# Products of the recurrence and their transposes over the whole 128 by 128 array

## The edit

Every product of "qkT", "S0", "score" and "recur" becomes one over 128 rows and 128 columns. q, k and v of a chunk now lie side by side in one tile of 192 columns per chunk, so that a transpose can take 128 columns (q with k, k with v), of which the result rows 0 to 63 are read. The transposed tile `qkT` and the state `S_bf` get 128 rows, and their rows 64 to 127 hold zeros; the state has zero columns too. `kvs` has 64 more columns of zeros for the last chunk. The product for the state takes k beside v as its weights, and its rows 64 to 127 aren't read. The results are read and written as before. GpSimd writes the zeros once, in the new stage "zeros". One sum of VectorE ("TD", number 3) moves from position 37 to 35.

```diff
--- before.py
+++ after.py
@@ -107,6 +107,7 @@
     slots[10] = [("gates_1", 0)]
     slots[12] = [("kvs_v", 0)]
     slots[16] = [("kvs_k", 0)]
+    slots[18] = [("zeros", 0)]
     for i in range(16):
         slots[max(4, 3 + 2 * i)].append(("px_sq", i))
         slots[5 + 2 * i].append(("px", i))
@@ -121,7 +122,7 @@
     slots[42] += [("px_scale", 1)]
     slots[43] += [("S0", 0)]
     slots[44] += [("res_load", 0), ("res_load", 1)]
-    for n, pos in enumerate((34, 34, 35, 37, 39, 44)):
+    for n, pos in enumerate((34, 34, 35, 35, 39, 44)):
         slots[pos].append(("TD", (0, 1, n)))
     slots[45].append(("SD_early", (0, 1)))
     slots[46].append(("SD_early", (0, 2)))
@@ -210,14 +211,13 @@
         m5 = [sb(f"m5_{i}", [128, 512], F32) for i in range(2)]
         wa = sb("wa", [128, NDC * WC], BF16)
         wo = sb("wo", [M + 1, D], BF16)
-        kv = sb("kv", [128, HCH * 128], BF16)
-        kvs = sb("kvs", [128, HCH * 128], BF16)
+        qkv = sb("qkv", [128, HCH * 192], BF16)
+        kvs = sb("kvs", [128, HCH * 128 + 64], BF16)
         kvp = sb("kvp", [128, NCH * 128], BF16)
-        qtk = sb("qtk", [128, HCH * 64], BF16)
-        qkT = sb("qkT", [M, HCH * 256], BF16)
+        qkT = sb("qkT", [128, HCH * 256], BF16)
         outsa = sb("outsa", [M + 1, NH], BF16)
         pt = [sb(f"pt{i}", [128, 128], BF16) for i in range(2)]
-        S_bf = [sb(f"S_bf{i}", [M, M], BF16) for i in range(2)]
+        S_bf = [sb(f"S_bf{i}", [128, 128], BF16) for i in range(2)]
         sg_all = sb("sg_all", [128, 3 * 512], F32)
         xr = [sb(f"xr{i}", [128, D], F32) for i in range(2)]
         con = sb("con", [128, NCST], F32)
@@ -338,6 +338,7 @@
         pool_prs = sem("pool_prs")
         pool_pe = sem("pool_pe")
         pool_res = sem("pool_res")
+        pool_zero = sem("pool_zero")
 
         def x_tile(i):
 
@@ -641,10 +642,9 @@
                 elif stage == "qkT":
                     c = i % 8
                     pe.wait_ge(dve_kvg, i + 1)
-                    pe.transpose(out=ps.bitcast(BF16)[0:M, 0:128], in_=qtk[:, c * 64:(c + 1) * 64],
-                                 identity=idb)
-                    pe.transpose(out=ps.bitcast(BF16)[0:M, 128:256],
-                                 in_=kv[:, c * 128:c * 128 + 64],
+                    pe.transpose(out=ps.bitcast(BF16)[:, 0:128],
+                                 in_=qkv[:, c * 192:c * 192 + 128], identity=idb)
+                    pe.transpose(out=ps.bitcast(BF16)[:, 128:256], in_=qkv[:, c * 192 + 64:(c + 1) * 192],
                                  identity=idb).then_inc(pe_qkT, 1)
 
                 elif stage == "px":
@@ -665,13 +665,15 @@
                 elif stage == "S0":
                     pe.wait_ge(dve_kvp, 2)
                     for cc in range(NCH):
-                        mm = pe.matmul(out=ps[0:M, 0:M], lhsT=kvp[:, cc * 128:cc * 128 + 64],
+                        mm = pe.matmul(out=ps[:, 0:M], lhsT=kvp[:, cc * 128:(cc + 1) * 128],
                                        rhs=kvp[:, cc * 128 + 64:(cc + 1) * 128],
                                        start=(cc == 0), stop=(cc == NCH - 1))
                     mm.then_inc(pe_S0, 1)
 
                 elif stage == "score":
                     c = i % 8
+                    if i == 0:
+                        pe.wait_ge(pool_zero, 4)
                     pe.wait_ge(act_qkT, i + 1)
                     pe.matmul(out=ps[:, 0:128], lhsT=qkT[:, c * 256 + 128:(c + 1) * 256],
                               rhs=qkT[:, c * 256:c * 256 + 128],
@@ -686,11 +688,12 @@
                         pe.wait_ge(dve_S0, 1)
                     else:
                         pe.wait_ge(dve_state, i)
-                    v_c = kvs[:, c * 128 + 64:(c + 1) * 128]
-                    pe.matmul(out=ps[0:M, 0:128], lhsT=v_c, rhs=pt[i % 2][:], start=True, stop=False)
-                    pe.matmul(out=ps[0:M, 0:128], lhsT=S_bf[i % 2][:],
+                    pe.matmul(out=ps[:, 0:128], lhsT=kvs[:, c * 128 + 64:(c + 1) * 128 + 64], rhs=pt[i % 2][:],
+                              start=True, stop=False)
+                    pe.matmul(out=ps[:, 0:128], lhsT=S_bf[i % 2][:],
                               rhs=qkT[:, c * 256:c * 256 + 128], start=False, stop=True)
-                    pe.matmul(out=ps[0:M, 128:192], lhsT=kvs[:, c * 128:c * 128 + 64], rhs=v_c,
+                    pe.matmul(out=ps[:, 128:192], lhsT=kvs[:, c * 128:(c + 1) * 128],
+                              rhs=kvs[:, c * 128 + 64:(c + 1) * 128],
                               start=True, stop=True).then_inc(pe_recur, 1)
 
                 elif stage == "gate":
@@ -892,9 +895,9 @@
                     if i == 0:
                         v.wait_ge(pool_pw, 1)
                     v.wait_ge(pe_kvg, i + 1)
-                    v.tensor_copy(out=kv[:, c * 128:(c + 1) * 128], in_=ps[:, 0:128])
+                    v.tensor_copy(out=qkv[:, c * 192 + 64:(c + 1) * 192], in_=ps[:, 0:128])
                     v.tensor_copy(out=zo[:, i:i + 1], in_=ps[:, 128:129])
-                    v.tensor_scalar(out=qtk[:, c * 64:(c + 1) * 64], in0=ps[:, 130:194],
+                    v.tensor_scalar(out=qkv[:, c * 192:c * 192 + 64], in0=ps[:, 130:194],
                                     scalar1=pw[:, 0:1], scalar2=None,
                                     op0=OP.mult).then_inc(dve_kvg, 1)
 
@@ -917,14 +920,15 @@
                     v.tensor_scalar(out=gd8[:, hs], in0=g8[:, hs], scalar1=pw[:, 2:3], scalar2=None,
                                     op0=OP.mult).then_inc(dve_gate, 1)
                 elif stage in ("kvs_v", "kvs_k"):
-                    half_of = lambda t, c0: bass.AP(t, c0, [[HCH * 128, 128], [128, HCH], [1, 64]])
+                    to_s = lambda c0: bass.AP(kvs, c0, [[HCH * 128 + 64, 128], [128, HCH], [1, 64]])
+                    of_qkv = lambda c0: bass.AP(qkv, c0, [[HCH * 192, 128], [192, HCH], [1, 64]])
                     per_token = lambda t: bass.AP(t, 8 * i, [[NCH, 128], [1, HCH], [0, 64]])
                     if stage == "kvs_v":
                         v.wait_ge(dve_gate, 3 * i + 3)
-                        v.tensor_tensor(out=half_of(kvs, 64), in0=half_of(kv, 64), in1=per_token(g8),
+                        v.tensor_tensor(out=to_s(64), in0=of_qkv(128), in1=per_token(g8),
                                         op=OP.mult)
                     else:
-                        v.tensor_tensor(out=half_of(kvs, 0), in0=half_of(kv, 0), in1=per_token(gw8),
+                        v.tensor_tensor(out=to_s(0), in0=of_qkv(64), in1=per_token(gw8),
                                         op=OP.mult).then_inc(dve_kvs, 1)
 
                 elif stage == "px":
@@ -990,7 +994,8 @@
 
                 elif stage == "S0":
                     v.wait_ge(pe_S0, 1)
-                    v.tensor_copy(out=S_bf[0][:], in_=ps[0:M, 0:M]).then_inc(dve_S0, 1)
+                    v.wait_ge(pool_zero, 4)
+                    v.tensor_copy(out=S_bf[0][0:M, 0:M], in_=ps[0:M, 0:M]).then_inc(dve_S0, 1)
 
                 elif stage == "mask":
                     v.wait_ge(pe_score, i + 1)
@@ -1004,7 +1009,7 @@
                     if i >= 8:
                         v.wait_ge(pe_wo, i - 7)
                     v.tensor_copy(out=outsa[0:M, c * 128:(c + 1) * 128], in_=ps[0:M, 0:128])
-                    v.scalar_tensor_tensor(out=S_bf[1 - i % 2][:], in0=S_bf[i % 2][:],
+                    v.scalar_tensor_tensor(out=S_bf[1 - i % 2][0:M, 0:M], in0=S_bf[i % 2][0:M, 0:M],
                                            scalar=pw[0:M, 3:4], in1=ps[0:M, 128:192],
                                            op0=OP.mult, op1=OP.add).then_inc(dve_state, 1)
 
@@ -1153,7 +1158,7 @@
                 elif stage == "qkT":
                     c = i % 8
                     s.wait_ge(pe_qkT, i + 1)
-                    s.activation(out=qkT[:, c * 256:(c + 1) * 256], in_=ps.bitcast(BF16)[0:M, 0:256],
+                    s.activation(out=qkT[0:M, c * 256:(c + 1) * 256], in_=ps.bitcast(BF16)[0:M, 0:256],
                                  func=AF.Copy).then_inc(act_qkT, 1)
 
                 elif stage == "px_sq":
@@ -1252,6 +1257,13 @@
                 elif stage == "decay_2":
                     g.tensor_tensor(out=pw[:, 4:4 + NCH], in0=bass.AP(dcy, 0, [[1, 128], [0, NCH]]),
                                     in1=pexp[:, 4:4 + NCH], op=OP.pow).then_inc(pool_pw, 1)
+                elif stage == "zeros":
+                    g.memset(kvs[:, HCH * 128:HCH * 128 + 64], 0.0).then_inc(pool_zero, 1)
+                    for t in S_bf:
+                        g.memset(t[:], 0.0).then_inc(pool_zero, 1)
+                    g.wait_ge(pool_zero, 3)
+                    g.memset(qkT[M:128, :], 0.0).then_inc(pool_zero, 1)
+                    g.wait_ge(pool_zero, 4)
                 elif stage == "stats":
                     g.wait_ge(dve_ve, i + 1)
                     g.tensor_tensor(out=rs[:, i:i + 1], in0=ve[:, i:i + 1], in1=mhalf[:],
```

## What the kernel has to compute

```python
def layer(x):                                   # (4, 4096, 1024)
    xn = layernorm(x)
    q, k, v = xn @ Wq, xn @ Wk, xn @ Wv         # 1024 -> 64
    g = sigmoid(xn @ Wg + bg)
    def scan_fn(S, inp):                        # S: (B, 64, 64)
        q_t, k_t, v_t, g_t = inp
        gk, gv = k_t * g_t[:, None], v_t * g_t[:, None]
        S = decay * S + gk[:, :, None] * gv[:, None, :]
        return S, einsum('bd,bde->be', q_t, S)
    s = outs @ Wo + bo                          # 64 -> 1024
    h = silu(xn @ wg.T) * (xn @ wu.T)           # 1024 -> 3072
    return x + s * silu(h @ wd.T)               # 3072 -> 1024
```

## Where the time went without the edit

| what | value |
|---|---|
| time, median of 3 runs | 523.67 us (523.34 to 524.44) |
| the profiled execution: its own time, its span | 524.51 us, 523.0 us |
| cores of that execution | 520.4 to 523.0 us, granted clock 0.994 to 1.0 |
| PE busy | 503.3 us (96%), 2722 matmuls |
| PEld (weight load) busy | 239.4 us (46%) |
| DVE busy | 360.6 us (69%) |
| ACT busy | 188.8 us (36%) |
| POOL busy | 121.4 us (23%) |
| chain that ended last | PE 87%, DVE 3%, issue 3% |

### Profiler output for the unedited kernel

The page is one execution under the profiler, slowest core; times in us unless marked ns, Lnnn a source line. Parts: engine busy times, 40 slices in busy tenths (PEclk is TensorE's granted clock), DMA queues, the critical chain, the costliest instruction groups (busy, mean ns, idle before and its releaser), DMA issues.

```text
span 523.0 us, 8803 instructions; the slowest of 8 cores (520.4 to 523.0 us)
## 1 busy us (share of the span) xinstructions
PE 503.3 (96%) x2722; PEld 239.4 (46%) x2722; DVE 360.6 (69%) x683; ACT 188.8 (36%) x296; POOL 121.4 (23%) x189
## 2 busy tenths in 40 slices
PE   4699999999999999999999999999999999999996
PEld 2355544444554444444554444444444444444442
DVE  3758676666668879887575766666666667966444
ACT  3434445444443331136611443333333343112111
POOL 2536322222327100245351511111111100000000
PEclk9899999999999999999999999999999999999999
DMA  8999998999999931196879985555545400041442
GB/s 237 198 99 161 155 158 129 153 160 150 146 149 196 144 122 41 61 261 202 243 183 198 158 187 82 80 82 80 82 81 81 80 3 1 17 144 69 113 140 80
DMA packets 37452, 66.77 MB, mean 128 GB/s; under 512 B 3295, under 2 KB 12639, under 8 KB 37408
## 3 DMA queue, kind: packets, MB, share of 16 engines
q0 software_dynamic: 18672, 36.19, 47.5%
q1 hardware_dynamic: 14928, 26.22, 16.0%
q10 hardware_dynamic: 3808, 3.81, 2.6%
HBM read 89.28 MB, written 8.39 MB: 187 GB/s over the span
## 4 chain that ended last, share of the span: by engine, by line
PE 87%; DVE 3%; issue 3%; POOL 2%; DMA 2%; ACT 1%; SPq 0%; DVEq 0%; POOLq 0%; ACTq 0%
PE bank L474 52%; PE bank L530 25%; DMA xs<-xtm 2%; PE bank L636 2%; PE bank L655 1%; PE bank L542 1%; PE bank L466 1%; ACT xnt_all L1142 1%; PE bank L618 1%; POOL rs L1257 1%; PE bank L456 1%; DVE bst L860 1%; DVE bst L861 1%; POOL t L1268 1%; PE bank L690 1%
## 5 line engine op out<-in xcount | busy, mean ns | idle before, releaser
L474 PE MATMUL bank<-xs,S_w 128*128 128x512 f16 x552 | 139.8, 379 | 0.0
L474 PE MATMUL bank<-xnT,gu 128*128 128x512 f16 x368 | 94.5, 379 | 0.0
L474 PEld LDWEIGHTS bank<-xs,S_w 128*128 128x128 f16 x552 | 52.0, 98 | 60.3
L1227 POOL DMA_DIRECT2D gu<-wgu x48 | 26.2, 546 | 184.7 <-PE bank L474 173.0
L1057 DVE TENSOR_TENSOR bank<-bank,m 128x512 f32<-128x512 f32 x46 | 32.2, 699 | 48.5 <-PE bank L474 48.5
L474 PEld LDWEIGHTS bank<-xnT,gu 128*128 128x128 f16 x368 | 34.7, 98 | 40.0 <-issue 0.2
L742 DVE SCALAR_TENSOR_TENSOR hT<-bank,sg_all 128x512 f16<-128x512 f32 x69 | 47.1, 689 | 7.0 <-PE bank L474 5.9
L1065 DVE TENSOR_TENSOR m<-bank,m 128x512 f32<-128x512 f32 x46 | 31.7, 690 | 26.0 <-PE bank L474 24.9
L474 PE MATMUL bank<-xs,gu 128*128 128x512 f16 x184 | 47.3, 380 | 0.7 <-DVE m L1065 0.7
L474 PE MATMUL bank<-xnT,S_w 128*128 128x512 f16 x184 | 47.2, 379 | 0.0
L1183 ACT ACTIVATE bank<-bank 128x512 f32<-128x512 f32 x46 | 26.8, 583 | 49.2 <-PE bank L474 49.2
(11 more groups left out here) (158 smaller groups left out, 718.9 us busy)
## 6 DMA issues: line engine op xcount, KB each, us to landing
gu<-wgu POOLq DMA_DIRECT2D x96, 256.0 KB, 7.6
xr<-xtm SPq DMA_DIRECT2D x16, 512.0 KB, 5.8
out<-xr SPq DMA_DIRECT2D x32, 256.0 KB, 2.1
wd<-wdt POOLq DMA_DIRECT2D x24, 256.0 KB, 9.6
xs<-xtm SPq DMA_DIRECT2D x8, 512.0 KB, 4.4
xr<-xpfm POOLq DMA_DIRECT2D x8, 512.0 KB, 10.5
hT<-gu SPq DMA_DIRECT2D x5, 512.0 KB, 5.9
wd<-xtm SPq DMA_DIRECT2D x4, 512.0 KB, 17.6
```

Source lines behind the costliest of these rows:

```text
L474: mm = pe.matmul(out=out[:], lhsT=weight(d), rhs=moving(d), start=(start and d == 0), stop=(d == 3), skip_group_check=True)
L1227: g.dma_start(out=gu[idx % NGU][:, 0:1024], in_=wgu[idx % NHC][:, 0:1024]).then_inc(ld_gate[idx % NGU], 16)
```

## Forecast, written ahead of the run

PE, 96% busy, was taken to set the time. Gains of 3.4 (transposes), 8.6 (score and recur) and 1.1 us (stages apart) sum to 13.1; less 0.6 for waits leaves 12.5: 511.2 us, range 508.8 to 514.0.

## Measured

The kernel now needs 2.4% less time.

The changed kernel took 511.18 us, the median of 4 runs (510.7 to 512.03), against 523.89 us for the kernel before (523.34 to 524.44). The ratio is 0.976, with a 95% interval of 0.974 to 0.978: a gain of 12.7 us.

A forecast was written before the change was run, and what follows sets the result against it.

The forecast's parts named there:

- That PE sets the time: Where the change acts, PE is 96% busy and hardly waits, so a small stage between large products counts in full.
- The transposes: qkT stages between large products: two transposes fall from 0.32 to 0.11 us, 0.21 for each of 16, 3.4 us.
- Score and recur: Score and recur stages together: 0.74 us falls to about 0.20, a gain of 0.54 for each of 16 pairs, 8.6 us.
- Where the two stand apart: In 11 pairs score and recur stand apart and pay the way in and out twice: 0.1 us more each, 1.1 us.
- the partial form: Small products using part of the array in qkT, score and recur, claimed to be dear beyond their columns.
- way in and out: Cost of entering and leaving partial products, paid twice where score and recur stand apart, estimated 0.1 us more each.
- 0.6 us lost to waits for the other engines: Mid-kernel, PE waits for the second half's normalized input; about 0.6 us may be lost as VectorE and ScalarE stay as fast.
- The way to the other side: Small chained products themselves are slow, and GpSimd's zeros delay a weight load before the dense first half: about 525 us; slower 0.02.

The follow-up runs named there:

- the four experiments: Changed kernel with parts put back: all products partial, 524.1 us; recur in one partial form, 514.63; recur in three forms, 517.3; score at 64 rows, 513.62.

## Afterwards

### Why the prediction was right

It said 511.2 us and the kernel took 511.18. That closeness is partly luck: the parts are known to about half a microsecond. The gain was forecast as 12.5 us and measured as 12.7, and the kernel before took 523.89 us beside the result, not the 523.67 from which the gain was subtracted; the two differences of 0.2 us cancel. But each term can be laid beside a measurement.

**That PE sets the time, so each gap on it counts in full.** Right. PE was 96% busy before and after, with the same 2722 matmuls, and its busy time fell by 14.3 us between the two profiled cores, whose spans fell by 13.9 us. The median time fell by 12.7 us.

**The transposes: 0.21 us gained in each of 16 stages, 3.4 us.** Right. In the trace after, two full transposes between large products cost 0.105 us, against 0.32 before; that is 0.215 each. The rate of 0.056 us for one small full-size product, taken from eight matmuls of 130 columns over the full array in the same kernel, held: the visits after come to 0.053 to 0.058 us for each transpose.

**Score and recur: 0.54 us gained in each of 16 pairs, 8.6 us.** Right. The pair in one visit went from 0.74 to 0.195 us, a gain of 0.55.

**Where the two stand apart, 0.1 us more each, 1.1 us.** Right in kind and near in size. A score alone gains 0.20 us (0.255 to 0.055) and a recur alone 0.445 (0.585 to 0.14), together 0.645, so 0.1 us more than the pair in one visit.

**The cause.** The main cause of the 12.7 us is that PE pays about 0.1 us each time the form changes, that is, the part of the array that a product uses: from 128 rows and 128 columns to 64 of either and back, or from one partial form to another. With all products put back to 64 rows or columns, and layout, zeros and the moved sum kept, the kernel took 524.1 us, so that the whole gain was gone. That it is the change of form, and not the partial product, is shown by two kernels with the same 48 partial products in recur: all three of a stage in one form took 514.6 us, with the middle one in a form of its own 517.3 us. The prediction named only "the partial form" and its "way in and out"; it needed no more, because it took the excess from whole visits. Had it counted by products, it would have been right in this kernel and near for the three forms (517.5 against 517.3 us), but 2.9 us too high for the one form. The Trainium skill, page "TensorEngine Tiling (Array Packing)", section "Key Properties", says that changing the tiling mode drains TensorE. The traces are in keeping with it: behind a change of form neither matmul nor weight load starts in its turn, but some 0.1 us late. They don't show that a drain is the reason.

**The sum.** The order of the stages has 124 changes of form in the kernel before; at the 0.1 to 0.11 us that the visits show they are 12.4 to 13.6 us. By stages: transposes 3.4, scores alone 2.2, recur alone 4.9, both in one visit 2.75, and S0 0.15 us, together 13.4. S0 was left out by the prediction. Measured was 12.7, within an interval of 11.7 to 13.5.

**0.6 us lost to waits for the other engines.** Near in size, wrong in place. The prediction looked at the normalized input of the second half. There the wait of PE from 150 to 300 us is 1.2 us before and 0.9 to 1.6 us after. New is a wait that all eight cores have, and that neither the kernel before nor one of the four experiments has on any core; since the kernel with all products partial kept the moved sum and the layout, the wait comes with the faster PE and not with these. The waits of PE, engine and line waited for, total us, times, longest, in the kernel after:

```profile
PE bank L691 <- DVE pt L1002: 0.4, 1, 0.4
PE bank L475 <- DVE sg_all L840: 0.3, 1, 0.3
```

(The second is there on three of the eight; before, one core has it with 0.2 us. The slowest core also waits 0.6 us once for a sum of weights, as no other does. So 0.44 us has a place, and the rest of the 0.7 us between the 13.4 by stages and the 12.7 measured is within the interval.) In the timelines of PE and DVE it is seen where the first comes from:

```profile
201.17 0.22 PE L691 MATMUL bank<-pt,kvs 128*128 128x128 bf16 x1 [0.44 <-DVE pt L1002]
```

```profile
196.58 2.35 DVE L816 TENSOR_TENSOR gu<-xnT,wd 128x2048 f16<-128x2048 f16 x2
198.85 0.41 DVE L816 TENSOR_TENSOR xpsq_all<-xnT,wd 128x512 f16<-128x512 f16 x1
199.19 0.41 DVE L816 TENSOR_TENSOR kvp<-xnT,wd 128x512 f16<-128x512 f16 x1
199.53 0.75 DVE L816 TENSOR_TENSOR S_w<-xnT,wd 128x512 f16<-128x512 f16 x2
200.20 0.28 DVE L1011 CAST outsa<-bank 64x128 bf16<-64x128 f32 x1
200.40 0.26 DVE L1012 SCALAR_TENSOR_TENSOR S_bf<-S_bf,pw,bank 64x64 bf16<-64x64 bf16 x1
200.59 0.34 DVE L1002 SCALAR_TENSOR_TENSOR pt<-bank,gd,con 128x128 bf16<-128x128 f32 x1
```

At the start of the down product DVE has a row of sums without a pause, as long as before, and the mask for the next chunk stands behind them. PE used to arrive 1.25 us after its end, as the rows of the mask and of the product behind it in the kernel before show (below); now it arrives first and waits 0.44 us.

```profile
206.32 0.33 DVE L997 SCALAR_TENSOR_TENSOR pt<-bank,gd,con 128x128 bf16<-128x128 f32 x1
```

```profile
207.90 0.24 PE L690 MATMUL bank<-pt,kvs 128*64 128x128 bf16 x1
```

**The way to the other side, about 525 us.** It was that small chained products are slow by themselves and that the zeros hold up a weight load. Neither is there. Over the full array, products of 128 moving columns start every 0.055 us, chained or not. The zeros take 1.8 us for the large tile and 0.6 us for the rest on POOL, which even so waits 163 us for PE before it starts the transfers of weights (173 before), and PE has no new wait from 60 to 170 us, where they are written.

### What to carry to other kernels

Read a small stage's cost from the start of the large matmul before it to the start of the one behind it, and compare it with a stage of full-size products in the same place; the difference is what the form costs, and it needs no model. Where small matmuls are strewn among full-size ones on a busy TensorE, count the changes of form, not the products: pad with zeros and ignore the extra result rows, or, if that isn't possible, at least give neighbours the same rows and columns. At full size the moving columns decided what a product cost here (0.055 us for 128 of them, 0.03 for 64), and the added rows and columns of weights nothing, so the padding itself is free on PE, and its price is memory and one write of zeros; as PE gets faster, look for the engine with the fullest stretch, because there the first of the gain is given back.

### What the runs showed of the hardware

- A change of form costs about 0.1 us in either direction, whether it is rows that change (64 rows, 128 columns: 0.20 us for two), columns (128 rows, 64 columns: 0.21 us for two) or one partial form for another (0.24 us for two).
- Inside one partial form the rate is nearly the full one. In the kernel before, the 16 products of S0 with 64 moving columns took 0.62 us from the first to the start of the score behind them, one change of form in it, so 0.033 us each; at full size they take 0.46 us, 0.029 each. The row of the kernel before in the timeline of PE is

```profile
180.46 0.69 PE L668 MATMUL bank<-kvp 128*64 128x64 bf16 x16
181.08 0.23 PE L676 MATMUL bank<-qkT 64*128 64x128 bf16 x1
```

- 65 rows are no partial form. The output products of the recurrence use 65 rows and 128 columns, stand between full ones and pay no change. In the timeline of PE after, such a product starts 2.59 us after twelve large matmuls begin, which is their own time, and the next one 0.22 us behind it, the time of 512 moving columns (2.59 by 12):

```profile
195.17 2.75 PE L531 MATMUL bank<-wd,hT 128*128 128x512 f16 x12
197.76 0.38 PE L543 MATMUL bank<-wo,outsa 65*128 65x512 bf16 x1
197.98 2.75 PE L531 MATMUL bank<-xnT,kvp 128*128 128x512 f16 x12
```

- These rows also show that the change of type between large (f16) and small (bf16) products costs nothing.
- A weight load of 128 rows and 64 columns is no shorter than one of 128 by 128: 106 ns against 98 ns. What it loses behind a change of form is its head start. Whether the 0.1 us is the array emptying, the load that can't be hidden (it is about as long), or both, these runs don't tell apart.
- The zero rows cost no clock: the mean granted clock was 0.998 to 1.0 on all cores after, 0.994 to 1.0 before.
